# Order of the last batch's reciprocal and the third batch's residual at the end of a two-layer attention kernel

**Profiler page.** How to read it: one execution, slowest core, us unless ns; L and a number is a source line. 1 busy time by engine, 2 the same in 40 slices (tenths; PEclk the granted TensorE clock), 3 DMA queues, 4 the chain that set the end, 5 groups by cost and what they waited for, 6 DMA issues and landing times.

```text
span 250.7 us, 5456 instructions; the slowest of 8 cores (247.9 to 250.7 us)
## 1 busy us (share of the span) xinstructions
PE 231.2 (92%) x1990; PEld 189.6 (76%) x1990; DVE 148.6 (59%) x308; ACT 141.3 (56%) x478; POOL 130.8 (52%) x146
## 2 busy tenths in 40 slices
PE   4887899999999989987999999999999998899993
PEld 2655677888888778865888888887879886678882
DVE  2962697557658965625554455454184238988913
ACT  2673766547666632557666655354345436797750
POOL 0590776657638883107833663433343999942210
PEclk9999999999999999999999999999999999999999
DMA  5689727873301202200010000000010000000000
GB/s 115 179 189 263 237 61 162 279 191 97 92 4 40 54 0 42 79 1 0 4 39 0 3 0 3 1 3 0 3 18 0 3 0 0 0 3 3 17 16 26
DMA packets 11003, 13.94 MB, mean 56 GB/s; under 512 B 993, under 2 KB 7778, under 8 KB 10978
## 3 DMA queue, kind: packets, MB, share of 16 engines
q1 hardware_dynamic: 10832, 13.53, 20.6%
q10 hardware_dynamic: 146, 0.07, 0.2%
HBM read 13.27 MB, written 0.33 MB: 54 GB/s over the span
## 4 chain that ended last, share of the span: by engine, by line
PE 70%; DVE 12%; ACT 6%; DMA 5%; issue 3%; POOL 3%; SPq 0%; DVEq 0%; POOLq 0%
PE pAB L715 29%; PE pY L715 11%; PE pO L715 10%; PE pS L715 9%; PE pT_ L793 6%; DMA staging<-in_k_rest 4%; ACT prob L556 3%; DVE nmx L1192 2%; DMA xc<-in_x 2%; PE pT_ L1014 2%; PE pY L1014 1%; DVE oT L1212 1%; DVE kT L1182 1%; DVE prob L1314 1%; DVE q_rest L1121 1%
## 5 line engine op out<-in xcount | busy, mean ns | idle before, releaser
L405 POOL TENSOR_TENSOR prob<-prob,rden 128x512 f32<-128x512 f32 x40 | 40.8, 1040 | 66.5 <-DVE rden L1201 66.3
L556 ACT ACTIVATE prob<-pS,nmx 128x128 f32<-128x128 f32 x160 | 56.2, 377 | 27.6 <-DVE nmx L1192 27.6
L1192 DVE TENSOR_REDUCE nmx<-pS 128x4 f32<-128x512 f32 x40 | 25.7, 685 | 30.6 <-PE pS L715 30.6
L547 ACT ACTIVATE pT<-pT_ 128x512 f32<-128x512 f32 x29 | 17.6, 608 | 30.9 <-PE pT_ L793 30.8
L556 ACT ACTIVATION_READ_ACCUMULATOR prob<-pS,nmx 128x1 f32 x160 | 34.7, 217 | 0.0
L793 PE MATMUL pT_<-ident,prob 128*128 128x128 f32 x160 | 24.5, 275 | 2.4 <-ACT pT L547 1.6
L715 PE MATMUL pS<-kT,qT 64*128 64x128 f32 x320 | 23.2, 284 | 1.8 <-ACT prob L556 1.3
L793 PEld LDWEIGHTS pT_<-ident,prob 128*128 128x128 f32 x160 | 19.1, 141 | 6.7 <-issue 4.1
L715 PEld LDWEIGHTS pS<-kT,qT 64*128 64x128 f32 x320 | 19.5, 187 | 6.2 <-issue 5.5
L715 PE MATMUL pO<-pT,V 128*64 128x128 f32 x320 | 21.9, 279 | 0.7 <-ACT pT L547 0.7
L1182 DVE COPY kT<-pAB 128x512 f32<-128x512 f32 x19 | 13.1, 688 | 13.6 <-PE pAB L715 13.6
(11 more groups left out here) (254 smaller groups left out, 547.6 us busy)
## 6 DMA issues: line engine op xcount, KB each, us to landing
staging<-in_k SPq DMA_DIRECT2D x5, 320.0 KB, 4.2
staging<-in_v SPq DMA_DIRECT2D x4, 320.0 KB, 9.3
staging<-in_q SPq DMA_DIRECT2D x3, 320.0 KB, 3.0
strA<-in_wo SPq DMA_DIRECT2D x1, 800.0 KB, 11.2
strB<-in_wo SPq DMA_DIRECT2D x1, 800.0 KB, 9.7
staging<-in_q_rest SPq DMA_DIRECT2D x3, 240.0 KB, 5.6
row<-in_rows SPq DMA_DIRECT2D x1, 640.0 KB, 12.0
staging<-in_w SPq DMA_DIRECT2D x2, 320.0 KB, 2.9
```

The source lines that it names most:

```text
L405: pool.tensor_tensor(v, v, rden[:, u % 2, hh, :].unsqueeze(2).broadcast_to([P, B, N]), ALU.mult).then_inc(norm_done, 1)
L547: nc.scalar.activation(pT[:, hh, :], pT_[:, :], ACT.Copy).then_inc(t_done, 1)
L556: last = nc.scalar.activation(prob[:, u % 2, hh, b * N:(b + 1) * N], pS[hh][:, b * N:(b + 1) * N], ACT.Exp, bias=nmx[:, u % 2, hh, b:b + 1 ...
L1192: nc.vector.tensor_reduce(nmx[:, u % 2, hh, :], pS[hh][:, :].rearrange("p (b n) -> p b n", b=B), AX.X, ALU.max, negate=True).then_inc(m_do ...
```

**Old kernel.**

- time before: 268.14 us, median of 3 runs (253.2 to 275.96)
- the profiled execution, its own time: 252.71 us
- its span on the slowest core: 250.7 us (all cores 247.9 to 250.7)
- granted TensorE clock of that core: 1.000
- busy: TensorE / VectorE / ScalarE / GpSimd: 231.2 / 148.6 / 141.3 / 130.8 us
- batch stores issued from 240 us on: 3, 80 KB each, median 1.6 us to landing

**Task.**

```python
q = _split_heads(hidden_states @ Wq.T, H)
k = _split_heads(text @ Wk.T, H)
v = _split_heads(text @ Wv.T, H)
out_text = _merge_heads(_attend(q, k, v, sm_scale))
...
out_ip = _merge_heads(_attend(q, k_ip, v_ip, sm_scale))
out = out_text + IP_SCALE * out_ip
out = out @ Wo.T + bo
return out + residual
```

**Patch.** VectorE calls `sums_inverted(B - 1)` ahead of `result(B - 2)`, and TensorE's wait for the third batch's residual moves from ahead of the last spread to ahead of the last projection.

```diff
             def spread_sums(b):
                 pe.wait_ge(r1_done, b + 1)
-                if b >= 1:
+                if 1 <= b < B - 1:
                     pe.wait_ge(x3_done, b)
-                else:
+                elif b == 0:
                     pe.wait_ge(qT1_done, len(QGROUPS))
                 for k in range(OGROUPS):
                     if b == B - 1:
@@ def y1_product(b)
                     pe.wait_ge(wo3_in, 16)
                 if b < B - 1:
                     pe.wait_ge(o1_done, b + 1)
+                else:
+                    pe.wait_ge(x3_done, b)
                 for k in range(OGROUPS):
                     if b == B - 1:
                         pe.wait_ge(last_done, k + 1)
@@ VectorE, after the rounds
+            sums_inverted(B - 1)
             result(B - 2)
-            sums_inverted(B - 1)
             attended_last()
             result(B - 1)
```

**Forecast.** The prediction took a chain of single steps, not any engine's throughput, as the bound. Hiding the reciprocal beside the third projection saves 1.1 to 1.3 us; subtracted from the 268.14 us median this gives 266.9 us, range 251.0 to 270.0 us.

**After the run.** The edit saved 0.55% of the run time.

| | before | after |
|---|---|---|
| median | 252.73 us (14 runs, 251.69 to 283.52) | 251.47 us (14 runs, 250.71 to 268.76) |
| ratio | | 0.9945, 95% interval 0.9923 to 0.9966 |
| profiled execution, its own time | 252.71 us | 250.71 us |
| its span on the slowest core | 250.7 us (247.9 to 250.7) | 248.7 us (246.4 to 248.7) |

The kernel became 0.55% faster, 0.34 to 0.77% by the interval; of 252.73 us that is 1.4 us, 0.9 to 1.9. The three runs known beforehand, median 268.14 us, held two of the executions that the kernels here now and then show, 266.9 us and more (in those of the kernel after, two cores ran at a mean granted clock of 0.88 to 0.89), and the ratios leave these out while the medians count them.

The account below looks back on a forecast made before the run.

Parts of the forecast that it names:

- the level from which the saving was subtracted: Whole kernel: the saving was taken off the earlier median of 268.14 us, giving 266.9 us.
- The saving of 1.1 to 1.3 us: Kernel's end: reciprocal moves into VectorE's idle wait for the third projection, saving at most 1.28 us, 0.5% of the span.
- one semaphore hop more or less: Kernel's end: allowance on the at most 1.28 us saved, making it 1.1 to 1.3 us.
- ScalarE's copy: Last batch: the copy waits for the reciprocal, so moves 1.3 us earlier, ending about 245.5 us, after the third residual.
- Both ends meet: Kernel's end: reciprocal and third projection end about 244.9 us, freeing residual (244.99) and spread (244.97, 1.26 us earlier) at once.
- The way to the other side: VectorE's end: reciprocal outlasts the projection, third residual and store slip into the last store; about 0.33 us lost, 268.4 us.

**Why the prediction was right about the mechanism and wrong about the time.**

**What made the kernel faster.** VectorE's reciprocal of the last batch's sums (0.95 us) now runs beside TensorE's projection of the third batch (1.08 us) instead of behind it. That took 1.22 us off the end on each of the eight cores, measured from the start of that projection to the start of the last residual (4.57 to 3.35 us); the timed gain is 0.55% of 252.73 us, 1.4 us, interval 0.9 to 1.9. Cutting the projection to one of its three products, which halves its row to 0.54 us, shows it directly: 0.54 us came off that stretch in the old order, 0.00 in the new.

**The step that failed: the level from which the saving was subtracted.** The prediction subtracted its saving from the first median of before, 268.14 us, and gave 266.9 us; it said that its range was made wide for that. The level of the kernel before is 252.73 us by 14 runs, 15.4 us lower, and the kernel after takes 251.47 us. Against the true level 266.9 would be a kernel 5.6% slower, the opposite of what the argument said. The evidence was at hand: the three times behind 268.14 spread over 23 us (253.2 to 275.96), and the profiled execution, from which every term of the sum was read, took 252.71 us itself, with a span of 250.7. A saving read off an execution of 252.71 us belongs on that execution: 252.71 - 1.2 = 251.5 us. That the range of 251.0 to 270.0 us held the result, 0.5 us from its lower end, is owed to its width and not to the argument.

**The saving of 1.1 to 1.3 us: right.** It measured 1.22 us. The reciprocal's start moved by 1.30 us against the projection (forecast 1.28). Of these, 0.11 us were lost between the reciprocal and the last projection, and 0.03 won back on the way to the last residual. The loss comes from the wait that moved ahead of the last projection, which the prediction did not name and covered only by "one semaphore hop more or less": with it TensorE stands there for 0.10 us in which the profile shows nothing that it waits for. With that wait moved alone the stretch grew by 0.06 us and the time stayed (ratio 1.0, 0.9985 to 1.0014). ScalarE's copy (of the raw values, not of the sums as the prediction calls it) moved along as forecast: it ended 1.71 us after the start of the third projection (244.72 against 243.01 us), behind the third residual and just ahead of the first multiplication.

**Both ends meet: right.** The prediction had the projection and the reciprocal end together at about 244.9 us, so that residual and spread are free at once. Measured, they ended 1.08 and 1.10 us after the start of the projection, at 244.09 and 244.11 us on the slowest core (the ends of matmul rows are modelled); the chain of waits now names the reciprocal.

**The two halves of the edit: not told apart.** The prediction gave one sum for the whole. VectorE's order changed alone saved 0.80 us of the stretch (4.57 to 3.77) and 0.26% of the time (ratio 0.9974, 0.9950 to 0.9997), TensorE's wait moved alone nothing. The missing 0.42 us needs both: with the order alone the spread of the inverses over the channels stood behind the third residual and started 1.52 us after the reciprocal's start instead of 1.02.

**The way to the other side: did not happen.** The prediction feared that the reciprocal would push the third residual and its store back by about 0.33 us, to 268.4 us (268.14 + 0.33 is 268.47). That residual started 1.20 us after the start of its projection in both kernels. With the projection cut to one product in the new order it did have to wait for the reciprocal (244.06 us, against a projection that ended at 243.58), and the last residual came no later for it. But even there it started earlier than in the kernel before, counted from its projection; what a residual and a store pushed past their old place would cost, no run shows.

**Why order mattered at all.** In the kernel before, the last sums lay ready at 243.86 us, and the reciprocal started at 245.23, 0.24 us behind the start of a residual that it doesn't depend on. The Trainium skill, "PSUM — Partial Sum Buffer", section "Engine vs sequencer instructions", states that VectorE's queue is a strict FIFO; this trace agrees, with 1.37 us of waiting for an instruction whose data was there. ScalarE's copy of the raw values, which lie in the bank of the sums, starts only after the reciprocal, in the kernel after 0.12 us behind its end (244.11 to 244.23 us), by a wait in the code. The Trainium skill, "PSUM — Partial Sum Buffer", section "PSUM bank collisions raise a hardware error", gives the reason for such a wait: two engines may not access the same bank and 32 partitions at once, two readers included. No run here tried the copy without it.

**What to carry to other kernels.**

On an engine that works in program order, look for an instruction that has its data but stands behind one that waits; moved ahead, it costs nothing as long as it ends no later than what the other waits for; here the two ended 0.02 us apart. Look at the waits of the engine that uses its result in the same step: a wait left where the old order had it cost 0.42 of 1.22 us. And take a saving off the execution from which it was read, not off a median of three times that spread almost twenty times wider (22.8 us) than the saving; to measure it, choose a stretch that begins where nothing has changed yet.

**What the runs showed of the hardware.**

- Two VectorE instructions in a row overlap in the records. The old order's reciprocal starts 0.24 us after a residual that lasts 0.33 us, and of the three last multiplications, 0.28 to 0.29 us each, each starts 0.19 to 0.21 us after the one before. So the 128x160 addition ahead of the reciprocal costs 0.24 us and not its 0.33.
- A 128x128 reciprocal takes 0.95 us and a 128x128 multiplication on the same engine 0.28 to 0.29 us. The Trainium skill, "VectorE: DVE Perf Modes", section "First, the fixed hardware budget", says that the reciprocal is an iterative divide with a repeat count of 8; the trace agrees in direction, with 3.3 times the multiplication's time.
- The stretch from the third projection to the last residual, with dependent steps on TensorE, VectorE and ScalarE, repeats to 0.01 us on all eight cores of a run (3.34 to 3.35, 3.76 to 3.77, 4.02, 4.56 to 4.57, 4.62 to 4.63 us), while the point at which it begins scatters by 1.4 to 2.8 us over the cores of one execution.
- A wait more ahead of TensorE's last projection, although what it waits for was long done, goes with a later start: 0.14 to 0.15 us behind the end of the multiplication that the projection needs, against 0.05 to 0.06 us without it.
